# Three engines' unrolled batch loops written as hardware loops, in a transformer block

## The chip, the cores and the metric

The kernel runs on one core of a Trainium2 chip. The metric is the device time of one execution in microseconds (us), from the first to the last instruction with what lies around them; lower is better. The engines are named as in the profile: PE (TensorE), with PEld for its weight loads, DVE (VectorE), ACT (ScalarE), POOL (GpSimd) and SP (SyncE, which only issues transfers). Each runs its own instruction stream, and they meet through semaphores alone.

## The reference

The input is x of 8 batches by 512 tokens by 256 channels, float32. For each batch:

```python
mod = silu(c) @ wmod                       # six vectors of 256 for each batch
h = layernorm(x) * (1 + ca) + sa
x = x + ga * attention(h)                  # 16 heads, causal, latent q and k/v, rotary part of 64
h = layernorm(x) * (1 + cb) + sb
x = x + gb * (experts(h) + shared(h))      # 16 experts, top 4, at most 128 tokens each; shared MLP of 352
```

The expert part ranks the tokens of an expert over all eight batches, so it is finished once, behind the last batch.

## The kernel before

Every batch b goes through the same stages, with B = 8 batches, LAST = 7, NPAIR = 8 pairs of heads, and g = 8b + p the number of pair p over all batches.

- **step(p, b, ...)** is attention for one pair. PE makes scores in eight units (`scores`, lines L774 to L776), each followed by a maximum on DVE (`maxima`, L1408) and an exponential on ACT (`exps`, L1153). PE turns the probabilities (`turn_probs`, L795), ACT and DVE copy them out (L1162, L1422), and PE forms the values of the pair before (`values`, L816). The same step projects the query two pairs ahead (`q_latent`, `q_rotary`, L744 to L748); its rotary half goes through DVE (L1391, L1394) and POOL (`query_rotary`, L569 and L573). POOL widens the reciprocal sums (`widen`, L562), and PE spreads them (`spread_sums`, L805). SP moves the finished query with six transfers (`move_query`, L445).
- **middle(b, n, post, pre)** closes batch b and opens batch n = b + 1: output projection, second layernorm (DVE L1604, POOL `root` L540 and L542, DVE L1352), the shared MLP and the router (`turn_router`, L960; `route` on DVE), and the first projections of batch n.
- step 0 of batch n also holds what is left over from batch b: the shared MLP's down projection, the expert ranks (`ranks` on PE, L876 and L878) and the slots (`slots` on DVE, L1551 to L1559). POOL scatters the slots during the steps behind it (L631).

The order is written by hand, engine by engine. Before the change, SP and POOL run their batches in a loop of the hardware (`Fori`), six times, with a register that holds b, and batch 7 behind it as straight code with constants. PE, ACT and DVE have no hardware loop: Python unrolls `batch(b, b + 1, True)`, so that each of their waits compares a semaphore with a constant:

```python
steps(0, True)
for b in range(B - 2):
    batch(b, b + 1, True)
batch(B - 2, LAST, False)
step(NPAIR - 1, LAST, False, False)
middle(LAST, None, True, False)
```

Their `batch` is step 7 of batch b, the middle, step 0 of batch n and steps 1 to 6 of batch n.

A wait can be told from another by `wait_alone(eng, semaphore, value)`: with a constant it is a plain wait; with a register value it copies the value into a register of its own, and the wait stands apart from the instruction behind it. `maxima`, `variances`, `h1_statistics`, two places of `route`, `turn_router`, and most waits of POOL and SP use it. The other waits are plain `wait_ge`. `Chain` counts DVE's and POOL's waits on themselves: `ch.step` issues an instruction and waits for it, against base + n, where the base grows by CHAIN_BATCH = 52 with each batch.

SP's loop holds `batch(b, n, more)`: moves 0 and 1 of batch n, the rows of batch b, moves 2 to 5, `gate_rows(n)` and moves 6 and 7, with the loads of x and of the gates between them.

Of the kernel before, what the change touches and what calls it, by code (L numbers as in the profile page):

```python
# [24 lines left out]
B, S, H = 8, 512, 256  # L25
T = B * S
NT = S // P
LAST = B - 1
# [4 lines left out]
NPAIR = NH // 2  # L33
# [18 lines left out]
HALF = DR // 2  # L52


CHAIN_PROLOGUE, CHAIN_BATCH = 33, 52


MOVES = 6
# [23 lines left out]
def adaln_block(nc, x, wkva, wqnT, wqpe, wkT, wvT, wo, qgam, kgam, sgate, sup, sdown,  # L82
# [7 lines left out]
    def wait_alone(eng, semaphore, value):  # L90

        if not isinstance(value, int):
            value = eng.snap(eng.to_reg(value))
            eng.wait_ge(const_ready, 3)
        eng.wait_ge(semaphore, value)
# [5 lines left out]
    with ExitStack() as ctx:  # L103
        def sb(name, shape, dt=F32):
            return ctx.enter_context(nc.sbuf_tensor(name, shape, dt))
# [63 lines left out]
        base = sb("base", [P, NT, H])  # L169
# [229 lines left out]
        def _(sp):  # L399
# [39 lines left out]
            def store_rows(b):  # L439
                wait_alone(sp, h2_ready, b + 1)  # L440
                sp.dma_start(rows(h2_dram, b)[:, :, 0:H], h2[:]).then_inc(h2_out, 16)
# [5 lines left out]
            def move_query(b, p, fresh=False):  # L447

                g = b * NPAIR + p
                wait_alone(sp, latl_ready, g + 1)  # L450
                if not fresh:
                    wait_alone(sp, s_ps, NU * (g - 1))
                for h in range(2):
                    move(p, 0, 0, h, h * KL, KL)
                wait_alone(sp, pel_ready, g + 1)
                for h in range(2):
                    for half in range(2):
                        move(p, 1, KL + half * HALF, h, half * KL + h * HALF, HALF)
# [7 lines left out]
            def gate_rows(b):  # L466
                sp.dma_start(h2_dram[bass.ts(b, S), H:].unsqueeze(0),
                             mod_dram[bass.ds(b, 1), 3 * H:].unsqueeze(1).to_broadcast([1, S, H])).then_inc(gates_out, 16)
# [4 lines left out]
                sp.dma_start(x_in[:], rows(xr, n)).then_inc(x_landed, 16)  # L473

            def batch(b, n, more):
                for p in range(2):
                    move_query(n, p)
                store_rows(b)
                move_query(n, 2)
                if more:  # L480
                    load_x(n + 1)
                move_query(n, 3)
                store_batch(b)
                move_query(n, 4)
                load_modb(n)
                move_query(n, 5)
                gate_rows(n)
                for p in range(6, NPAIR):
                    move_query(n, p)

            for p in range(NPAIR):
                move_query(0, p, p < 2)
                if p == 2:
                    load_x(1)
            gate_rows(0)
            with sp.Fori(0, B - 2) as b:
                batch(b, b + 1, True)
            batch(B - 2, LAST, False)
            sp.wait_ge(scattered, LAST * NT * TOPK * 16)
            sp.dma_start(tab[:], tab_dram.rearrange("(p e) c -> p e c", p=P)).then_inc(tab_landed, 16)  # L500
            store_rows(B - 1)
# [204 lines left out]
        def _(pe):  # L706
# [113 lines left out]
            def step(p, b, first, more):  # L820

                g = b * NPAIR + p
                last = p == NPAIR - 1
                if p < NPAIR - 2:
                    q_rotary(p + 2, g + 2)
                elif not last:
                    pe.wait_ge(turned_ready, (b + 1) * NPAIR)
                    pe.wait_ge(oT_ready, g)  # L830
                    output(1, PEBANK, range(0, 3))
                else:
                    if more:
                        turn_h1(b + 1, 1, LATBANK)
                    pe.wait_ge(oT_ready, g)
                    output(1, PEBANK, (NPAIR - 3,))
                if first and more:
                    pe.wait_ge(mid_ready, 3 * b)
                    shared_down(0)
                scores(b, p, first, (3, 4))  # L840
                if p < NPAIR - 2:
                    q_latent(p + 2, g + 2)
                elif not last:
                    output(1, PEBANK, range(3, NPAIR - 3))
                else:
                    if more:
                        pe.wait_ge(hT_ready, 2 * (b + 2))
                    else:
                        pe.wait_ge(latl_ready, (b + 1) * NPAIR)
                    output(0, LATBANK, range(0, 3))  # L850
                scores(b, p, first, (5, 6, 7))
                if not first:
                    values(g - 1, b)
                if first and more:
                    shared_down(1)
                    pe.wait_ge(gated_ready, 2 * b - 1)
                turn_probs(g, first, (0, 1))
                if last:
                    output(0, LATBANK, range(3, NPAIR - 2))
                turn_probs(g, first, (2, 3))  # L860
                if p == NPAIR - 2 and more:
                    pe.wait_ge(latl_ready, (b + 1) * NPAIR)
                    turn_h1(b + 1, 0, LATBANK)
                turn_probs(g, first, (4, 5))
                spread_sums(g)
                if not last:
                    scores(b, p + 1, False, (0, 1, 2))
                if first and more:
                    pe.wait_ge(gated_ready, 2 * b)
                    ranks(b - 1)  # L870
# [165 lines left out]
                    shared_down(0)  # L1036
                    shared_down(1)

            def steps(b, more):

                for p in range(1, NPAIR - 1):
                    step(p, b, False, more)

            def batch(b, n, more):
                step(NPAIR - 1, b, False, True)
                middle(b, n, True, True)
                step(0, n, True, True)
                steps(n, more)

            pe.wait_ge(const_ready, 3)  # L1050
            turn_h1(0, 0, 6)
# [4 lines left out]
            absorb_query(0, range(NH // 2, NH)).then_inc(wabs_ps, 1)  # L1056
            middle(0, 0, False, True)
            step(0, 0, True, False)
            steps(0, True)
            for b in range(B - 2):  # L1060
                batch(b, b + 1, True)
            batch(B - 2, LAST, False)
            step(NPAIR - 1, LAST, False, False)
            middle(LAST, None, True, False)
            pe.wait_ge(gated_ready, 2 * B)

# [61 lines left out]
        def _(act):  # L1128
# [43 lines left out]
            def step(p, b, more):  # L1172
                g = b * NPAIR + p
                if p == NPAIR - 1 and more:
                    turned_h1(b + 1, LATBANK, 1)
                exps(g, (3, 4))
                if 0 < p < NPAIR - 2:
                    latent_high(b, p + 2)
                exps(g, (5, 6, 7))
                group_out(g, 0)  # L1180
                group_out(g, 1)
                if p == 0:
                    latent_high(b, p + 2)
                group_out(g, 2)
                if p < NPAIR - 2:
                    rotary_high(b, p + 2)
                elif p == NPAIR - 2 and more:
                    turned_h1(b + 1, LATBANK, 0)
                group_out(g, 4)
                sums_out(g)  # L1190
                if p < NPAIR - 1:
                    exps(g + 1, (0, 1, 2))

            def steps(b, more):
                for p in range(NPAIR - 1):
                    step(p, b, more)

            def batch(b, n, more):
                step(NPAIR - 1, b, True)
                middle(b, n, True, True)  # L1200
                steps(n, more)

            def tanh_gate(b, k, m, bank):

# [84 lines left out]
            turned_h1(0, PEBANK, 1)  # L1289
            query_high(0)  # L1290
            middle(0, 0, False, True)
            steps(0, True)
            for b in range(B - 2):
                batch(b, b + 1, True)
            batch(B - 2, LAST, False)
            step(NPAIR - 1, LAST, False)
            middle(LAST, None, True, False)


# [43 lines left out]
        def _(dve):  # L1343
            ch = Chain(dve, dve_chain)
# [337 lines left out]
                        gated(b, 1)  # L1682
                        same_tokens()

            def steps(b, more):

                for p in range(1, NPAIR - 1):
                    step(p, b, False, more)

            def batch(b, n, more):  # L1690

                ch.base, ch.n = CHAIN_PROLOGUE + b * CHAIN_BATCH, 0
                step(NPAIR - 1, b, False, True)
                middle(b, n, True, True)
                step(0, n, True, True)
                steps(n, more)

            dve.wait_ge(const_ready, 3)
            h1_statistics(0, 0)
# [36 lines left out]
            dve.wait_ge(wk_in, 6 * 16)  # L1736
            middle(0, 0, False, True)
            step(0, 0, True, False)
            steps(0, True)
            assert ch.n == CHAIN_PROLOGUE, ch.n  # L1740
            for b in range(B - 2):
                batch(b, b + 1, True)
                assert ch.n == CHAIN_BATCH, ch.n
            batch(B - 2, LAST, False)
            step(NPAIR - 1, LAST, False, False)
            middle(LAST, None, True, False)


# [91 lines left out]
```

## Time and profile before

| what | value |
|---|---|
| time, median of 3 runs | 1192.8 us (1192.75 to 1193.1) |
| the profiled execution: its time | 1192.75 us |
| its span, first to last instruction | 1190.9 us |
| instructions in the trace | 20543 |
| PE busy | 1108.2 us, 93% |
| DVE busy | 780.3 us, 66% |
| ACT busy | 628.1 us, 53% |
| POOL busy | 477.9 us, 40% |
| mean granted clock of TensorE | 0.981 |

The span is one execution. Busy time counts data instructions only: a wait, a branch and an instruction on registers show up as idle time of the engine, or not at all where the engine still works on what was issued before. Seven batches of about 132 us each fill most of the span; a prologue goes before and the experts come behind.

### The profile page before, as it was taken

The page shows a single profiled execution, that of the slowest core. Times are in us where ns is not written, and L with a number is a line of the kernel's source. Part 1 is how long each engine was busy: PE and PEld are TensorE (multiplying, and loading weights), DVE is VectorE, ACT ScalarE, POOL GpSimd, SP SyncE. Part 2 cuts the span into 40 slices and gives each one's busy share as a digit, 9 for nine tenths or more (in the row PEclk, how much of TensorE's full clock was granted, in tenths as well). Part 3 has the DMA queues.
Part 4 walks back from the last instruction along what each step waited for, and adds up shares of the span by engine and source line. Part 5 has one row for each costly group of instructions (what it writes and reads, how often), then busy time and mean ns, then how long its engine had stood idle before and what let it go on. Part 6 is the DMA issues. An engine that isn't in the chain of part 4 may idle for free.

```text
span 1190.9 us, 20543 instructions
## 1 busy us (share of the span) xinstructions
PE 1108.2 (93%) x6444; PEld 862.2 (72%) x6444; DVE 780.3 (66%) x2404; ACT 628.1 (53%) x1840; POOL 477.9 (40%) x524
## 2 busy tenths in 40 slices
PE   6699999999999999999999999999999999998792
PEld 3488777877688767877687768887688768885471
DVE  3567658774787568775777568775777378764541
ACT  2367635765377535764377625763476626762120
POOL 1223114651455324650455234641555234532364
PEclk8899999999999999999999999999999999999896
DMA  9353404450345104540345114530354114530893
GB/s 303 119 123 77 85 1 121 128 125 1 89 107 142 37 18 124 131 100 1 88 116 133 36 34 109 146 85 1 89 139 115 33 40 107 133 78 19 252 227 37
DMA packets 87551, 114.62 MB, mean 96 GB/s; under 512 B 16346, under 2 KB 51096, under 8 KB 87456
## 3 DMA queue, kind: packets, MB, share of 16 engines
q1 hardware_dynamic: 68416, 98.56, 32.8%
q0 software_dynamic: 7168, 6.20, 2.7%
q10 hardware_dynamic: 11872, 8.65, 2.6%
q8 instruction: 53, 0.87, 0.3%
q14 instruction: 42, 0.34, 0.1%
HBM read 35.56 MB, written 15.11 MB: 43 GB/s over the span
## 4 chain that ended last, share of the span: by engine, by line
PE 62%; DVE 16%; ACT 5%; issue 5%; POOL 5%; DMA 3%; SPq 2%; ACTq 1%; POOLq 0%; DVEq 0%
PE PS L816 11%; PE PS L795 9%; PE PS L776 5%; PE PS L775 5%; PE PS L774 5%; PE PS L974 3%; DVE probs L1408 3%; PE PS L945 3%; PE PS L805 2%; PE PS L924 2%; PE PS L926 2%; PE PS L744 2%; PE PS L746 2%; PE PS L745 2%; PE PS L748 2%
## 5 line engine op out<-in xcount | busy, mean ns | idle before, releaser
L1153 ACT ACTIVATE probs<-probs,nmax 128x512 f32<-128x512 f32 (+3 forms) x512 | 283.3, 554 | 170.7 <-DVE nmax L1408 167.8
L1408 DVE CUSTOM_DVE_ANT_0 probs<-PS,cmask 128x512 f32<-128x512 f32 (+3 forms) x512 | 229.3, 487 | 90.8 <-PE PS L776 90.6
L774 PE MATMUL PS<-kTh,qT 128*128 128x512 f32 (+3 forms) x512 | 177.0, 346 | 5.2 <-DMA qT<-qstage 5.2
L1162 ACT ACTIVATE pT<-PS 128x384 f32<-128x384 f32 (+3 forms) x320 | 125.3, 454 | 80.6 <-PE PS L795 80.6
L776 PE MATMUL PS<-kTh,qT 128*128 128x512 f32 (+3 forms) x512 | 165.8, 324 | 0.0
L775 PE MATMUL PS<-kTl,qT 128*128 128x512 f32 (+3 forms) x512 | 165.3, 323 | 0.0
L569 POOL TENSOR_TENSOR qr<-qr 128x512 f32<-128x512 f32 x64 | 81.5, 1274 | 206.5 <-DVE qr L1394 206.3
L795 PE MATMUL PS<-ident,probs 128*128 128x128 f32 x1280 | 158.4, 275 | 5.7 <-DVE nmax L1408 3.3
L795 PEld LDWEIGHTS PS<-ident,probs 128*128 128x128 f32 x1280 | 139.6, 140 | 19.8 <-issue 14.4
L816 PE MATMUL PS<-pT,kmat 128*64 128x512 f32 (+3 forms) x1024 | 152.0, 439 | 0.3 <-issue 0.3
L631 POOL DMA_INDIRECT tab_dram<-entry,slot x112 | 111.6, 996 | 33.1 <-issue 27.3
L945 PE MATMUL PS<-wvo,oT 128*128 128x256 f32 x512 | 121.1, 382 | 3.3 <-ACT hT L1215 3.3
L816 PEld LDWEIGHTS PS<-pT,kmat 128*64 128x64 f32 x1024 | 68.0, 136 | 76.0 <-issue 62.4
L1422 DVE COPY pT<-PS 128x512 f32<-128x512 f32 (+2 forms) x192 | 81.3, 464 | 63.2 <-PE PS L795 63.2
L573 POOL TENSOR_TENSOR qstage<-qr,qstage 128x512 fp32r<-128x512 f32 x64 | 82.5, 1289 | 75.9 <-ACT qstage L1148 75.9
L774 PEld LDWEIGHTS PS<-kTh,qT 128*128 128x128 f32 x512 | 97.0, 189 | 17.4 <-issue 7.2
L945 PEld LDWEIGHTS PS<-wvo,oT 128*128 128x128 f32 x512 | 93.0, 190 | 19.5 <-ACT hT L1215 6.3
L775 PEld LDWEIGHTS PS<-kTl,qT 128*128 128x128 f32 x512 | 97.0, 190 | 8.6 <-issue 1.7
L776 PEld LDWEIGHTS PS<-kTh,qT 128*128 128x128 f32 x512 | 97.0, 189 | 5.4
L1153 ACT ACTIVATION_READ_ACCUMULATOR probs<-probs,nmax 128x1 f32 x512 | 95.5, 186 | 0.0
L1394 DVE TENSOR_TENSOR qr<-PS,sinT_sb 64x512 f32<-64x512 f32 x128 | 88.1, 688 | 2.6
L1431 DVE TENSOR_TENSOR oT<-PS,th 128x512 f32<-128x512 f32 x64 | 44.0, 688 | 59.9 <-PE PS L816 59.9
(254 smaller groups left out, 1808.7 us busy)
## 6 DMA issues: line engine op xcount, KB each, us to landing
qT<-qstage SPq DMA_DIRECT2D x128, 256.0 KB
qT<-qstage SPq DMA_DIRECT2D x256, 128.0 KB
x_in<-in_x SPq DMA_DIRECT2D x8, 512.0 KB, 4.0
modb<-mod_dram SPq DMA_DIRECT2D x8, 512.0 KB, 4.6
h_dram<-mod_dram SPq DMA_DIRECT2D x8, 512.0 KB, 9.3
h_dram<-h SPq DMA_DIRECT2D x8, 512.0 KB, 3.3
out<-base SPq DMA_DIRECT2D x8, 512.0 KB, 3.5
pT<-in_wo SPq DMA_DIRECT2D x1, 2048.0 KB, 10.9
```

What stands on the lines that cost most here:

```text
L573: pool.tensor_tensor(qstage[slot][:, 3, :], qr[:, 0, :], qstage[slot][:, 2, :].bitcast(F32), ALU.subtract).then_inc(pel_ready, 1)
L631: pool.indirect_dma_start(tab_dram[:, :], bass.IndirectOffsetOnAxis(ap=slot[:, j:j + 1], axis=0), entry[:, j, :], None, bounds_check=NE * ...
L774: pe.matmul(PS[:, bank, 0:n], qh, kTh[:, 0:n], start=True, stop=False)
L775: pe.matmul(PS[:, bank, 0:n], qh, kTl[:, 0:n], start=False, stop=False)
L776: pe.matmul(PS[:, bank, 0:n], ql, kTh[:, 0:n], start=False, stop=True).then_inc(s_ps, 1)
L795: mm = pe.transpose(PS[:, bank, col:col + P], probs[:, UO[u] + j * P:UO[u] + (j + 1) * P], ident[:])
L816: mm = pe.matmul(PS[h * KL:(h + 1) * KL, OBANK, j * P:S], kmat[:, j, 0:KL], pT[:, h, j, j * P:S], start=j == 0, stop=j == NT - 1)
L945: mm = pe.matmul(PS[:, bank, 0:H], oT[:, p, bass.ts(t, P)], wvo[:, p, :], start=p == 0, stop=p == NPAIR - 1)
L1153: act.activation(probs[:, UO[u]:UO[u] + UW[u]], probs[:, UO[u]:UO[u] + UW[u]], ACT.Exp, scale=-1.0, bias=nmax[:, u:u + 1], accum_out=psums ...
L1162: cp = act.activation(pT[:, h, 0:i + 1, bass.ts(i, P)], PS[:, bank, col:col + UW[u]].rearrange("p (j q) -> p j q", q=P), ACT.Copy)
L1394: return dve.tensor_tensor(qr[to:to + KL, 1, :], PS[frm:frm + KL, PEBANK, :], sinT_sb[frm:frm + KL, :], ALU.mult)
L1408: dve.tensor_tensor_reduce(out=probs[:, UO[u]:UO[u] + UW[u]], in0=PS[:, SBANK[u], 0:UW[u]], in1=cmask[:, S - UW[u]:S], scale=-1.0, scalar= ...
```

## The change

PE, ACT and DVE now run their batches in a hardware loop of seven rounds, `Fori(0, LAST)`, and the cut is elsewhere: a round is steps 1 to 7 of batch b, the middle, and step 0 of batch b + 1. So the code jumps back between step 0 and step 1. Steps 1 to 7 of batch 7 and its middle stand behind the loop. b is a register in the loop, so every wait that depends on b compares with a register, and DVE's chain base is worked out from it. SP's loop keeps its six rounds but is cut behind move 4; with that `gate_rows(0)` is issued between moves 5 and 6 of batch 0 instead of behind move 7, and `gate_rows(LAST)` behind move 7 of batch 7 instead of between moves 5 and 6. POOL is as before. No data instruction is added or removed on any engine, and apart from those two transfers none changes its place in its engine's order.

```diff
-CHAIN_PROLOGUE, CHAIN_BATCH = 33, 52
+CHAIN_PROLOGUE, CHAIN_BATCH = 29, 52
...
             def batch(b, n, more):
+                for p in range(5, NPAIR):
+                    move_query(b, p)
+                    if p == 5:
+                        gate_rows(b)
                 for p in range(2):
                     move_query(n, p)
...
                 move_query(n, 4)
                 load_modb(n)
-                move_query(n, 5)
-                gate_rows(n)
-                for p in range(6, NPAIR):
-                    move_query(n, p)
-
-            for p in range(NPAIR):
+
+            for p in range(5):
                 move_query(0, p, p < 2)
                 if p == 2:
                     load_x(1)
-            gate_rows(0)
             with sp.Fori(0, B - 2) as b:
                 batch(b, b + 1, True)
             batch(B - 2, LAST, False)
+            for p in range(5, NPAIR):
+                move_query(LAST, p)
+            gate_rows(LAST)
...
-            steps(0, True)
-            for b in range(B - 2):
-                batch(b, b + 1, True)
-            batch(B - 2, LAST, False)
-            step(NPAIR - 1, LAST, False, False)
+            with pe.Fori(0, LAST) as b:
+                pairs(b, True)
+                middle(b, b + 1, True, True)
+                step(0, b + 1, True, True)
+            pairs(LAST, False)
             middle(LAST, None, True, False)
...
-            steps(0, True)
-            for b in range(B - 2):
-                batch(b, b + 1, True)
-            batch(B - 2, LAST, False)
-            step(NPAIR - 1, LAST, False)
+            step(0, 0, False)
+            with act.Fori(0, LAST) as b:
+                pairs(b, True)
+                middle(b, b + 1, True, True)
+                step(0, b + 1, True)
+            pairs(LAST, False)
             middle(LAST, None, True, False)
...
-            steps(0, True)
             assert ch.n == CHAIN_PROLOGUE, ch.n
-            for b in range(B - 2):
-                batch(b, b + 1, True)
+            with dve.Fori(0, LAST) as b:
+                pairs(b, CHAIN_PROLOGUE + b * CHAIN_BATCH, True)
+                middle(b, b + 1, True, True)
+                step(0, b + 1, True, True)
                 assert ch.n == CHAIN_BATCH, ch.n
-            batch(B - 2, LAST, False)
-            step(NPAIR - 1, LAST, False, False)
+            pairs(LAST, CHAIN_PROLOGUE + LAST * CHAIN_BATCH, False)
             middle(LAST, None, True, False)
```

`pairs(b, ...)` is steps 1 to 7 of batch b on the three engines.

## Rows read from the trace of the kernel before

**Rows 1.** The page's first part: busy us (share of the span) and instructions.
```profile
span 1190.9 us, 20543 instructions
PE 1108.2 (93%) x6444; PEld 862.2 (72%) x6444; DVE 780.3 (66%) x2404; ACT 628.1 (53%) x1840; POOL 477.9 (40%) x524
```

**Rows 2.** Busy time by stretch: stretch, length, busy (x instructions), clock.
```profile
core 0: us, PE busy (x) PEld busy (x) DVE busy (x) ACT busy (x) POOL busy (x), PEclk, DMA share, GB/s
367.95:379.10 11.15, 11.15 (x77) 9.18 (x75) 8.32 (x26) 8.09 (x25) 6.09 (x6) 1.00 0.50 117
...
282.00:414.00 132.00, 128.61 (x763) 100.94 (x763) 92.24 (x289) 75.52 (x224) 56.06 (x61) 1.00 0.34 85
```

**Rows 3.** Waits of PE from 282 to 1080 us: total us, times, longest.
```profile
PE PS L912 <- DVE h L1352: 4.9, 6, 0.9
...
PE PS L816 <- issue: 0.3, 1, 0.3
```

**Rows 4.** The pair of 356 to 369 us: start us, us, engine, line.
```profile
366.34 0.60 POOL L562 COPY mid<-prec 128x512 f32<-128x512 f32 x1
367.51 0.60 PE L805 MATMUL PS<-ident,mid 128*128 128x128 f32 x4
```

**Rows 5.** Around the coming jump, between step 0 and step 1.
```profile
466.48 0.53 ACT L1162 ACTIVATE pT<-PS 128x384 f32<-128x384 f32 x1
...
467.24 0.34 PE L774 MATMUL PS<-kTh,qT 128*128 128x384 f32 x1
...
468.18 0.19 PE L878 MATMUL PS<-beforeb,onesb 128*128 128x64 bf16 x1
468.21 0.48 PE L744 MATMUL PS<-ql0h,wq0h 128*128 128x512 f32 x1
...
470.43 0.18 DVE L1559 CAST slot<-slotf 128x16 uint32<-128x16 f32 x1
470.52 0.28 DVE L1408 CUSTOM_DVE_ANT_0 probs<-PS,cmask 128x128 f32<-128x128 f32 x1
...
472.13 0.29 PE L774 MATMUL PS<-kTh,qT 128*128 128x256 f32 x1
```

**Rows 6.** DMA queues (packets, MB, share of 16 engines), and issues by size and landing.
```profile
q8 instruction: 53, 0.87, 0.3%
q14 instruction: 42, 0.34, 0.1%
x_in<-in_x SPq DMA_DIRECT2D x8, 512.0 KB, 4.0
h_dram<-mod_dram SPq DMA_DIRECT2D x8, 512.0 KB, 9.3
kg_sb<-in_kgam SPq DMA_DIRECT2D x1, 32.0 KB, 4.8
```

**Rows 7.** POOL in its loop and, from 951 us, in straight code.
```profile
459.86 1.31 POOL L603 TENSOR_TENSOR before<-before,mask 128x16 f32<-128x16 f32 x4
...
554.17 0.25 POOL L540 TENSOR_SCALAR ssq<-ssq 128x8 f32<-128x8 f32 x1 [9.14 <-ACT sq L1238]
554.50 1.67 POOL L542 TENSOR_TENSOR ssq<-ssq,mhalf 128x8 f32<-128x8 f32 x1
...
951.40 0.25 POOL L540 TENSOR_SCALAR ssq<-ssq 128x8 f32<-128x8 f32 x1 [9.07 <-ACT sq L1238]
951.73 1.67 POOL L542 TENSOR_TENSOR ssq<-ssq,mhalf 128x8 f32<-128x8 f32 x1
...
989.18 1.12 POOL L603 TENSOR_TENSOR before<-before,mask 128x16 f32<-128x16 f32 x4
```

**Rows 8.** POOL's first gather of the expert part.
```profile
1113.12 1.23 POOL L678 DMA_INDIRECT x_in<-h_dram,toku  x1 [11.22 <-issue]
```

**Rows 9.** Waits of PE's weight loads from 282 to 1080 us.
```profile
PEld PS L795 <- issue: 10.9, 47, 0.8
...
PEld PS L960 <- issue: 4.6, 6, 0.8
```

More of the change, by code:

```diff
@@ L1037, in middle, with pairs @@
                     shared_down(1)
-            def steps(b, more):
-                for p in range(1, NPAIR - 1):
+            def pairs(b, more):
+                for p in range(1, NPAIR):
                     step(p, b, False, more)
[L1044 to L1048, printed above, removed]
             pe.wait_ge(const_ready, 3)
@@ L1192, in step, with pairs @@
                     exps(g + 1, (0, 1, 2))
-            def steps(b, more):
-                for p in range(NPAIR - 1):
+            def pairs(b, more):
+                for p in range(1, NPAIR):
                     step(p, b, more)
[L1198 to L1201, printed above, removed]
             def tanh_gate(b, k, m, bank):
@@ L1683, in middle, with pairs @@
                         same_tokens()
-            def steps(b, more):
-                for p in range(1, NPAIR - 1):
+            def pairs(b, base, more):
+                ch.base, ch.n = base, 0
+                for p in range(1, NPAIR):
                     step(p, b, False, more)
[L1690 to L1696, printed above, removed]
             dve.wait_ge(const_ready, 3)
```

## The prediction, made before the changed kernel was run

> **What bounds the kernel now.** I read the page's first part for the shares [rows 1], then the busy time by stretch [rows 2], then who keeps PE waiting [rows 3], then the timeline of one pair [rows 4] and of the place where the new code will jump back [rows 5]. The reader is to see that PE is the bound. In a pair in the steady part PE is busy all of its 11.15 us, DVE for 8.32 and ACT for 8.09 [rows 2]. Over a batch PE is busy 128.61 of 132.00 us, so some 3.4 us of a batch are idle, in the middle. Eight groups of waits make them up, from DVE's normalised rows (4.9 us in six batches) down to 0.3 us in all that no engine explains [rows 3]. So PE does not starve for code in the unrolled version, which leaves little for a loop to win. The second thing to see is how much room the other engines have within a pair: POOL's widened sums end at 366.94 and PE takes them up at 367.51 [rows 4]. That is 0.57 us, the tightest margin that I found; DVE's units, rotary part and POOL lie on the way to it.
>
> **The change, part by part.** No data instruction is added or removed. So the sum has two kinds of term: what a jump back costs, and what a wait against a register costs.
>
> *The jumps.* Seven rounds make six jumps back on each of PE, ACT and DVE; the seventh runs on into the code behind. The trace has jumps already, five on POOL and five on SP, with short bodies. POOL's first instruction of a round comes after 9.14 us of idleness in the loop and after 9.07 in straight code [rows 7]: whatever the jump costs is hidden in that idle time. Instruction fetch is visible as two queues: q8 moves 53 packets of 16.4 KB, q14 42 packets of 8.1 KB [rows 6]. PE's 12,888 instructions [rows 1] make 0.87 MB at 67.5 bytes each, so q8 is PE's. At that rate DVE and ACT, with 4244 instructions, take 0.29 MB, 35 of q14's 42 packets; the 7 left are no more than the code of POOL and SP needs once. So short bodies were not fetched again at their jumps, where one packet a jump would have been ten more.
>
> The new bodies are longer. PE's round is 763 + 763 of its 12,888 instructions [rows 1, 2], 6.3 packets of 53. DVE's is 289 of 4244 and ACT's 224, at least 2.4 and 1.9 packets at 8.1 KB each (67.5 bytes), and more with the instructions that work out registers. No row shows a jump over such a distance. From below its price is nothing, if the target is still in the engine. From above it is a fetch of the target, with nothing queued in the engine to cover it: at most the 4.8 us that the small load of kg_sb took [rows 6]. I take a fetch, because a body of over six packets is far from POOL's, which is one or two, and price it by the nearest load: x_in lands after 4.0 us with 32 KB on each of 16 engines, two packets' worth. A packet of q8 takes 0.3% of 16 engines' 1190.9 us over 53, or 1.08 us. So 4.0 - 2 x 1.08 + 1.08 = 2.9 us for one block.
>
> What of it is covered? The last wait in front of PE's jump that binds is that for ACT's copy, over at 467.01; PE resumes at 467.24 and has work until L744 at 468.21 [rows 5]. The issuing side can lead by something between 0 and 1.0 us; I take 0.4, so PE loses 2.5 us. What is queued behind PE's jump is step 1's projection (L744 to L748) and its scores, and DVE waits for those. DVE jumps behind `slots`, at about 470.5, and needs its next code for unit 3's maximum (470.52 now). With 2.9 us it has it at 473.4 and is done at 473.7; PE needs that maximum for unit 6 at 472.13 + 2.5 = 474.6. So DVE's jump hides behind PE's, and ACT's, which comes before both are done, too. Six jumps at 2.5 us: **15.0 us**.
>
> The Trainium skill ("Runtime: NRT & Kernel Launch", section "Instruction fetch mechanics") says that fetch ahead is purely sequential, and that a taken branch out of the current window waits for a DMA fetch of its target. [...]
>
> *The waits.* Two prices can be read from POOL, whose last batch has constants where the six before have registers. A plain wait against a register costs nothing: from L540 to L542 it is 0.33 us both ways [rows 7]. A `wait_alone` costs 0.07 us where the engine is idle at it: 9.14 against 9.07 us of idleness; and four chained ones take 1.31 against 1.12 us [rows 7], 0.06 each if the three inside are counted. Both rows are POOL's. DVE may be slower at it, so I bound the price at 0 and 0.15 (twice) and take 0.07. Where do such waits lie on the path of the end? In a pair they must come through the 0.57 us: unit 5's maximum is the only one at which DVE has been idle for PE, units 6 and 7 come behind it under 0.4 to 0.6 us of DVE work, so the margin shrinks to about 0.5, and the pair stays at 11.15. In the middle and step 0 there is no such cover: two in `variances`, two in `route`, one in `turn_router`, and three of `maxima`. Eight at 0.07 in each of seven batches: **3.9 us**. If the pair's cover were gone, each 0.1 us in a pair would cost 0.1 x 49 = 4.9 us more.
>
> *SP.* The cut alone moves nothing. `gate_rows(0)` goes between two moves of queries, as it does in the other batches, where the pair takes 11.15 us all the same [rows 2]. `gate_rows(LAST)` is issued some 15 us later and lands in 9.3 [rows 6], long before POOL's first gather at 1113.12 [rows 8]. **0**, by cover of that gap.
>
> Sum: 15.0 + 3.9 = 18.9 us on the profiled execution's 1192.75 us, which is 0.05 below the median: 1211.7.
>
> **The rivals.**
>
> *The target is still there.* Then a jump costs a branch, and only the waits are left: 1192.75 + 3.9 = about 1197. For it: the jumps of POOL and SP caused no fetch [rows 6]. Against it: these bodies are many times longer. It decides at PE: where q8's packets fall to about 53 - 6 x 6.3 = 15. A case in between has PE's target there and DVE's not: DVE is then 2.3 us late (8.1 KB at half the packet time), keeps PE waiting about 1.7, and six of those give 1207.
> The Trainium skill ("Advanced Engine Details and Errata", section "ISA Cache") gives 32 KB of instruction store and 128 KB on TensorE; by it PE's 103 KB would fit, and this rival would win. Its section "Control Flow Timing" has about 0.11 us for a compare and branch, an estimate of 0.7 us for six.
>
> *The pairs slip.* DVE has 26 data instructions in a pair [rows 2] and some twenty waits, each now with register work. If that costs more than the 0.57 us of room [rows 4], PE waits in every pair: at 0.3 us over, 49 pairs make 15 us more, 1227. From 0.57 us added in a pair it decides. Against it: DVE and ACT are idle for some 2.8 and 3.1 us of a pair, and the plain register wait was free on POOL.
>
> *It gets faster.* The unrolled code has to be streamed, and PE's weight loads show idle time put down to issue: 4.6 us at L960 in six batches, up to 0.8 each [rows 9]. If those were waits for code and a held loop had none, and if the fetches were none either, 7 x 0.8 = 5.6 us would go and the waits' 3.9 come: 1191.0. Decided where PE's idle time for "issue" is above 0.56 us a batch. Against it: PE itself shows 0.3 us in six batches [rows 3]; the weight loads' idle time lies under running matmuls.
>
> **How the numbers follow.** I give the forecast 0.62, with its own range from a jump at 0.7 us (a packet's time alone, less the cover) to one at 4.4: 1201 to 1223. The held target, with the case in between, gets 0.22, the slipping pairs 0.11, faster 0.05. The range that leaves out no more than 2 in 10 goes from 1195 to 1230. A difference of 0.2%, 2.4 us, is about what a measurement of this kernel can tell from no change. Of the held target's 0.22, some 0.05 lie within it, the rest is slower: faster 0.05, same 0.05, slower 0.90.
>
> **What would show it.** Right: q8's and q14's packet counts about as before or higher, in spite of the shorter code; once a round, between L878 and the next L744, an idle stretch of PE of 2 to 3 us; pairs at 11.15 us; PE's busy time unchanged; the middle longer by about 0.5 us. Wrong: no gap there, and q8 at some 15 packets (held), or pairs above 11.15 us (slip). It would also be wrong if the jumps of DVE or ACT are longer than PE's and then show as waits of PE for L1408 or L1153 in step 1.

## The result and the profile after

| | before | after |
|---|---|---|
| median | 1192.95 us (1192.75 to 1193.18, 4 runs) | 1227.53 us (1223.66 to 1228.07, 4 runs) |
| ratio, 95% interval | | 1.0289, 1.0271 to 1.0307 |
| profiled execution | 1192.75 us | 1228.22 us |
| mean granted clock of TensorE | 0.981 | 0.967 |

The change costs 34.6 us. That is slower, as forecast, but almost twice the 18.9 us of the sum. It lies above the 1201 to 1223 us of the forecast itself and inside the wide range of 1195 to 1230. The page's first part of the changed kernel answers to [rows 1]:

```profile
span 1226.0 us, 23471 instructions
PE 1127.5 (92%) x6444; PEld 867.9 (71%) x6444; DVE 783.1 (64%) x2404; ACT 628.2 (51%) x1840; POOL 478.0 (39%) x524
```

The span is 35.1 us longer. PE has the same 6444 matmuls, but it is busy for 1127.5 us instead of 1108.2. So the growth is in two halves: 19.3 us more of busy time, and 98.5 - 82.7 = 15.8 us more of idle time. The prediction had idle time alone.

The busy time by stretch, of the second batch and of a pair, as in [rows 2], and then of two stretches behind the second jump back:

```profile
289.60:426.89 137.29, 131.33 (x763) 101.46 (x763) 92.61 (x291) 75.64 (x223) 56.10 (x61) 0.99 0.33 81
357.00:368.00 11.00, 11.00 (x75) 9.00 (x74) 8.23 (x26) 8.10 (x24) 8.42 (x8) 1.00 0.57 143
343.00:348.00 5.00, 2.40 (x12) 1.78 (x10) 1.11 (x6) 0.33 (x3) 0.00 (x0) 1.00 0.94 256
348.50:354.00 5.50, 5.41 (x29) 2.89 (x29) 3.96 (x13) 3.02 (x10) 1.82 (x2) 0.69 0.00 1
```

(Length, then busy us of PE, PEld, DVE, ACT and POOL, the granted clock, the DMA share and GB/s.) A pair still keeps PE busy throughout. The damage is in one place. From 343 to 348 us PE works for 2.40 of 5.00 us, and right behind it PE is busy, but at a granted clock of 0.69, a mixture of its two levels (1.2 GHz would show as 0.50, 2.4 GHz as 1.00). Before, the whole batch ran at 1.00.

The timeline around that jump answers to [rows 5] (start us, length us, engine, line; in brackets the idle time before it and what ended it):

```profile
341.19 0.19 PE L880 MATMUL PS<-beforeb,onesb 128*128 128x64 bf16 x1
341.22 0.47 PE L746 MATMUL PS<-ql0h,wq0h 128*128 128x512 f32 x1
...
343.56 0.17 DVE L1551 CAST slot<-slotf 128x16 uint32<-128x16 f32 x1
...
344.95 0.34 PE L778 MATMUL PS<-kTh,qT 128*128 128x384 f32 x1
...
347.54 0.29 DVE L1400 CUSTOM_DVE_ANT_0 probs<-PS,cmask 128x128 f32<-128x128 f32 x1 [3.80 <-issue]
...
347.88 0.40 ACT L1149 ACTIVATE probs<-probs,nmax 128x128 f32<-128x128 f32 x1 [4.67 <-DVE nmax L1400]
347.90 0.38 PE L776 MATMUL PS<-kTh,qT 128*128 128x256 f32 x1 [2.60 <-DVE nmax L1400]
...
348.61 0.19 PEld L776 LDWEIGHTS PS<-kTh,qT 128*128 128x128 f32 x1 [0.30 <-DVE nmax L1400]
...
349.09 4.03 PE L818 MATMUL PS<-pT,kmat 128*64 128x512 f32 x16
```

PE jumps between L880 and L746 without any gap. DVE jumps behind L1551. Where its next maximum followed within 0.1 us [rows 5], it now comes 3.8 us later, and what ended the idle time is "issue": nothing that the profile shows, neither data nor a semaphore. In that gap, from 343.73 to 347.54 us, the queue of DVE's instructions moved two packets:

```profile
q14 instruction: 2, 0.02, 1.1%
```

PE has work for a while, then waits 2.60 us for that maximum. For unit 7 its weight load waits another 0.30 us, for DVE's next maximum. Behind that the sixteen matmuls of the values take 4.03 us.

The waits of PE from 150 to 1110 us (total us, times, longest) answer to [rows 3]:

```profile
PE PS L776 <- DVE nmax L1400: 16.1, 6, 2.8
PE PS L914 <- DVE h L1344: 5.5, 7, 0.9
```

and those of DVE:

```profile
DVE probs L1400 <- issue: 23.3, 6, 4.0
```

Six jumps, 3.9 us each on DVE, of which 2.7 reach PE. The 16.1 us are as much as the whole growth of PE's idle time, 15.8. The margin of [rows 4] is still there, since the sums that POOL finishes at 366.01 are taken up at 366.46:

```profile
365.40 0.61 POOL L564 COPY mid<-prec 128x512 f32<-128x512 f32 x1
...
366.46 0.60 PE L807 MATMUL PS<-ident,mid 128*128 128x128 f32 x4
```

The queues that carry instructions answer to [rows 6]:

```profile
q14 instruction: 84, 0.69, 0.2%
q8 instruction: 16, 0.26, 0.1%
```

q8, PE's, fell from 53 packets to 16: PE's body was fetched once and kept. From 188 to 1034 us q8 moves no packet at all, where it moved 41 before. q14, that of the other engines, doubled from 42 to 84: theirs were fetched again and again, although the code is shorter.

The stretch from the second batch's latent projection (L976) to the same work of the last batch spans six rounds. Here are its ends in the timeline of the changed kernel, then in that of the kernel before (L974 there):

```profile
150.97 4.47 PE L976 MATMUL PS<-wkva_sb,hT 128*128 128x320 f32 x16
...
978.69 4.47 PE L976 MATMUL PS<-wkva_sb,hT 128*128 128x320 f32 x16
```

```profile
152.07 4.47 PE L974 MATMUL PS<-wkva_sb,hT 128*128 128x320 f32 x16
...
945.98 4.47 PE L974 MATMUL PS<-wkva_sb,hT 128*128 128x320 f32 x16
```

That is 827.7 us now, and 793.9 us before. So 33.8 of the 35.1 us are made in these six rounds, 5.6 us a round, and the experiments below are read by this distance: with 16.1 us of waits in it, over half is still to be explained.

### The profile page after: what moved, and what is told of

It is laid out like the page before. It is cut to its first block, busy times and chain, and to the rows that moved or that the text cites. A ratio compares the mean times of both kernels' runs of the same rounds, so it can differ in the third digit from the quotient of the medians.

```text
span 1226.0 us, 23471 instructions
## 1 busy us (share of the span) xinstructions
PE 1127.5 (92%) x6444; PEld 867.9 (71%) x6444; DVE 783.1 (64%) x2404; ACT 628.2 (51%) x1840; POOL 478.0 (39%) x524
## 4 chain that ended last, share of the span: by engine, by line
PE 67%; DVE 9%; issue 8%; POOL 5%; ACT 4%; ACTq 2%; DMA 2%; SPq 2%; DVEq 0%; POOLq 0%
PE PS L818 11%; PE PS L797 9%; PE PS L776 6%; PE PS L778 6%; PE PS L777 6%; PE PS L955 3%; PE PS L976 3%; PE PS L947 3%; PE PS L807 2%; PE PS L926 2%; PE PS L928 2%; PE PS L746 2%; PE PS L747 2%; PE PS L748 2%; PE PS L750 2%
## 5 line engine op out<-in xcount | busy, mean ns | idle before, releaser
L776 PE MATMUL PS<-kTh,qT 128*128 128x512 f32 (+3 forms) x512 | 179.6, 351 | 21.5 <-DVE nmax L1400 16.1
L778 PE MATMUL PS<-kTh,qT 128*128 128x512 f32 (+3 forms) x512 | 167.1, 326 | 0.0
L818 PE MATMUL PS<-pT,kmat 128*64 128x512 f32 (+3 forms) x1024 | 162.3, 461 | 0.3 <-issue 0.3
L818 PEld LDWEIGHTS PS<-pT,kmat 128*64 128x64 f32 x1024 | 71.1, 143 | 83.1 <-issue 69.3
L776 PEld LDWEIGHTS PS<-kTh,qT 128*128 128x128 f32 x512 | 98.0, 191 | 37.4 <-DVE nmax L1400 20.4
```

The costliest lines, as they stand in the source:

```text
L776: pe.matmul(PS[:, bank, 0:n], qh, kTh[:, 0:n], start=True, stop=False)
L778: pe.matmul(PS[:, bank, 0:n], ql, kTh[:, 0:n], start=False, stop=True).then_inc(s_ps, 1)
L818: mm = pe.matmul(PS[h * KL:(h + 1) * KL, OBANK, j * P:S], kmat[:, j, 0:KL], pT[:, h, j, j * P:S], start=j == 0, stop=j == NT - 1)
```

## The experiments

Each starts from the changed kernel, and each ratio is to the kernel before in runs on the same chip (its medians there are 1194.3 to 1195.6 us), with the 95% interval. "L976 to L976" is the distance above: 793.9 us before, 827.7 us in the changed kernel. It is taken from one execution of each kernel.

### 1. No loop on the three engines: the new cut and SP's order alone

```diff
-            with pe.Fori(0, LAST) as b:
+            for b in range(LAST):
```

and the same on ACT and DVE.

> The changed kernel with all three engines unrolled again, so that only SP's new cut of its loop is left. Theory A (only DVE's jump back costs time: its code is fetched anew while nothing covers it, PE waits for unit 3's maximum, and its clock falls behind it): the time is that of the kernel before, 1193 us within 2, with 53 packets on q8 and 42 on q14. Rival B (register waits cost the time on every engine): the same time here. Rival C (SP's cut costs a part): 1195 to 1200 us. So this run decides on C alone.

Measured: 1194.26 us, ratio 1.0003 (0.9993 to 1.0013). L976 to L976 is 946.73 - 152.86 = 793.9 us, q8 moves 53 packets and q14 42, all as before. SP's moved transfers and the place of the cut cost nothing; the whole 34.6 us come from the hardware loops.

### 2. DVE alone in a loop

PE and ACT unrolled as in 1.

> Only DVE in a hardware loop; PE and ACT unrolled with constants. Theory A: about all of the loss is here, 1225 to 1229 us, with six idle stretches of DVE of some 4 us that nothing explains and q14 well above 42 packets. Rival B (each engine's register waits add their share): between, 1205 to 1215 us. Rival D (ACT's jump costs as much and lies behind DVE's): as A, so it needs the next two runs.

Measured: 1225.75 us, ratio 1.0273 (1.0242 to 1.0303), the same as the full change within the intervals. The waits of DVE, then of PE, from 150 to 1110 us, and the queue:

```profile
DVE probs L1400 <- issue: 23.6, 6, 4.2
```

```profile
PE PS L776 <- DVE nmax L1400: 16.3, 6, 3.0
```

```profile
q14 instruction: 65, 0.53, 0.1%
```

One engine's loop brings nearly all of it, with PE's code straight. And looping DVE raises q14 from 42 to 65 packets: its body is fetched again. The first of the six waits, 2.73 us, is not followed by a fall of the clock: it is 1.00 from 212 to 218 us, and that batch is the shortest of the six, 136.0 us against 137.4 to 138.6.

### 3. PE and ACT in loops, DVE straight

```diff
-            with dve.Fori(0, LAST) as b:
+            for b in range(LAST):
```

> PE and ACT in hardware loops, DVE unrolled with constants. Theory A: 1193 to 1195 us, no idle stretch of PE between step 0 and step 1, q8 at 16 packets. Rival B (register waits of PE and ACT cost): 1200 us or more, spread over all pairs. Rival D (ACT's jump fetches its code too and shows once DVE's does not cover it): 1200 to 1215 us, with an idle stretch of ACT in front of unit 3's exponential in step 1.

Measured: 1196.91 us, ratio 1.0016 (1.0004 to 1.0028). q8 moves 15 packets, q14 61:

```profile
q14 instruction: 61, 0.50, 0.1%
q8 instruction: 15, 0.25, 0.1%
```

There is no gap of PE at its jump. This is the other side of experiment 2: the loop of PE, for which the prediction charged 15.0 us, costs with ACT's some 2 us. That is 2 us above the 1193 to 1195 that I expected. L976 to L976 is 947.99 - 153.76 = 794.2 us, 0.3 above straight code, so the rounds themselves hold next to nothing of it.

### 4. ACT alone in a loop

> Only ACT in a hardware loop. Beside the run with PE and ACT it tells whose a difference is; its packets on q14 tell whether ACT's body, some 370 instructions, is fetched again at the jump. Theory A: 1193 to 1195 us; q14 stays near 42 less what the shorter code saves (some 10 packets), if the body is held, and goes to 50 or more if it is not. Rival D: 1200 to 1215 us.

Measured: 1193.25 us, ratio 0.9995 (0.9985 to 1.0004), with q14 at 61 packets against the 42 of experiment 1. A held body would have lowered the number. From 188 to 1034 us alone it is 48 packets against 30, three more a jump. So ACT's body is fetched again, and the time doesn't show it. Its next exponential waits for a maximum of DVE in any case. A stall that the chain of waits does not pass through cost nothing here.

### 5. DVE's loop cut in front of the middle

```diff
-            with dve.Fori(0, LAST) as b:
-                pairs(b, CHAIN_PROLOGUE + b * CHAIN_BATCH, True)
+            pairs(0, CHAIN_PROLOGUE, True)
+            steps_links = ch.n
+            with dve.Fori(0, LAST - 1) as b:
+                ch.base, ch.n = CHAIN_PROLOGUE + steps_links + b * CHAIN_BATCH, 0
                 middle(b, b + 1, True, True)
                 step(0, b + 1, True, True)
+                for p in range(1, NPAIR):
+                    step(p, b + 1, False, True)
```

The last middle and step 0 follow as straight code. The body is as long and is fetched as before, at five jumps instead of six, but the jump now stands where DVE waits up to 6.4 us for the last values of the batch anyway.

> The changed kernel with DVE's loop cut elsewhere: steps 1 to 7 of batch 0 stand in front of it, a round is the middle, step 0 and steps 1 to 7 of the next batch, six rounds, five jumps back. The jump then falls where DVE waits 6.4 us for PE's values (oT of the last pair). PE and ACT as changed. Theory A (the loss is DVE's fetch at the jump, as long as nothing covers it): the idle stretch of some 3.8 us and the fall of PE's clock behind it go, the jump still fetches (q14 about as before, near 80 packets), and the time is 1194 to 1198 us. Rival B (it is the register waits of DVE that cost, or DVE's loop as such): 1215 us or more.

Measured: 1197.19 us, ratio 1.0020 (1.0011 to 1.0030). PE's waits hold no line of L776, and DVE's none of "issue". The queues are those of refetched bodies:

```profile
q14 instruction: 82, 0.66, 0.2%
q8 instruction: 16, 0.26, 0.1%
```

As much code is fetched, 82 packets against 84, and 32 of the 34.6 us are gone, inside the 1194 to 1198 us expected. So it is not the fetch that costs but where DVE does without its instructions.

### 6. DVE's branch back announced

The loop can tell the engine ahead of the branch that it will be taken:

```diff
-            with dve.Fori(0, LAST) as b:
+            with nc.Fori(0, LAST, engines=[mybir.EngineType.DVE], hint_back_edge=True) as b:
```

> The changed kernel with one instruction more at the head of DVE's round, which tells the sequencer where its closing branch will go, so that the target can be fetched ahead. Cut, waits and bodies as changed. Theory A: if the announcement works, DVE's 3.8 us of unexplained idleness at the jump shrinks below 1 us and the time falls to 1195 to 1200 us with the jumps where they are; if it does nothing, 1226 us. Rival B (register waits): 1226 us whichever way.

Measured: 1202.31 us, ratio 1.0059 (1.0044 to 1.0075). The timeline at the second jump:

```profile
341.65 0.29 DVE L1400 CUSTOM_DVE_ANT_0 probs<-PS,cmask 128x128 f32<-128x128 f32 x1 [0.88 <-issue]
...
343.11 0.40 ACT L1149 ACTIVATE probs<-probs,nmax 128x128 f32<-128x128 f32 x1 [2.87 <-DVE nmax L1400]
```

DVE's idle time at a jump falls from 3.9 to 0.88 us, PE no longer waits for that maximum, and four fifths of the loss go. The time is above the 1195 to 1200 us that I expected. That the stall is a fetch of the target fits once more, since only one instruction was added, which says early where the branch goes. q14 is hardly lower:

```profile
q14 instruction: 79, 0.65, 0.2%
```

But ACT now starts 1.2 us behind the maximum that it needs (read out at 341.95), as its own jump is not announced. Is that the rest?

### 7. PE alone in a loop, two batches in a round

```diff
-            with pe.Fori(0, LAST) as b:
+            def round_of(b):
...
+            with pe.Fori(0, LAST - 1, 2) as b:
+                round_of(b)
+                round_of(b + 1)
+            round_of(LAST - 1)
```

A body of 12.6 packets' worth instead of 6.3, and two jumps instead of six.

> Only PE in a hardware loop, with two batches in a round (three rounds, two jumps back, then batch 6 as straight code), DVE and ACT unrolled. PE's body is twice as long, some 200 KB where the changed kernel's is 100. Theory A with a store that holds a body up to a size: now PE's target is gone at the jump, q8 moves more than the code once, and PE stands idle at its own jump by some 2 to 4 us, twice: 1197 to 1204 us. Rival E (PE's jumps cost nothing at any length): 1193 us, and no idle stretch.

Measured: 1206.59 us, ratio 1.0101 (1.0085 to 1.0118). PE's instruction queue:

```profile
q8 instruction: 58, 0.95, 0.3%
```

Its waits from 150 to 1110 us:

```profile
PE PS L746 <- issue: 5.8, 2, 3.1
```

The timeline at the first jump, and the busy time around it:

```profile
335.22 0.19 PE L880 MATMUL PS<-beforeb,onesb 128*128 128x64 bf16 x1
338.50 0.49 PE L746 MATMUL PS<-ql0h,wq0h 128*128 128x512 f32 x1 [3.08 <-issue]
```

```profile
335.00:338.50 3.50, 0.42 (x6) 0.26 (x5) 2.53 (x12) 1.90 (x6) 0.04 (x1) 1.00 0.74 177
338.50:342.00 3.50, 3.50 (x11) 2.94 (x12) 0.30 (x2) 0.49 (x2) 0.00 (x0) 0.59 0.68 147
```

The time is above the 1197 to 1204 us of my expectation. But this is the mechanism that the prediction had for PE, at its place: between L880 and L746 PE stands still for 2.9 us on average, which is the size taken from x_in's landing. It needs a body twice as long. With 6.3 packets (103 KB) PE holds its loop, with 12.6 (207 KB) it fetches it again, 58 packets. The batches with a jump are 4.8 and 5.2 us longer than those without, though PE was idle for only 2.9 us: the granted clock is 0.59 behind the gap, a loss that my expectation left out.

The Trainium skill ("Advanced Engine Details and Errata", section "ISA Cache") gives TensorE 128 KB of instruction store; a body of 103 KB that is kept and one of 207 KB that is not agree with it.

### 8. DVE with two batches in a round, the rest as changed

The edit of 7 on DVE, so two jumps of DVE.

> The changed kernel with two batches in a round of DVE's loop: two jumps back instead of six, the same register waits in six of the batches. Theory A: a third of the loss, 1193 + 11 = 1204 us, within 3, with two idle stretches of DVE of about 4 us. Rival B (register waits): about the whole loss, 1222 us or more.

Measured: 1205.53 us, ratio 1.0091 (1.0076 to 1.0107). DVE's waits from 150 to 1110 us:

```profile
DVE probs L1400 <- issue: 7.9, 2, 4.0
```

The two moments in the timeline at which PE goes on:

```profile
343.55 0.39 PE L776 MATMUL PS<-kTh,qT 128*128 128x256 f32 x1 [2.67 <-DVE nmax L1400]
344.75 2.38 PE L818 MATMUL PS<-pT,kmat 128*64 128x512 f32 x16
...
611.94 0.50 PE L776 MATMUL PS<-kTh,qT 128*128 128x256 f32 x1 [2.83 <-DVE nmax L1400]
613.49 3.34 PE L818 MATMUL PS<-pT,kmat 128*64 128x512 f32 x16
```

The same place in the straight code of experiment 1:

```profile
340.78 0.29 PE L776 MATMUL PS<-kTh,qT 128*128 128x256 f32 x1
...
341.52 2.38 PE L818 MATMUL PS<-pT,kmat 128*64 128x512 f32 x16
```

The busy time behind each of the two moments:

```profile
343.50:350.00 6.50, 6.35 (x47) 4.67 (x48) 5.62 (x16) 5.51 (x17) 2.01 (x3) 1.00 0.06 22
611.90:618.00 6.10, 6.06 (x33) 3.93 (x34) 4.60 (x13) 3.81 (x13) 1.82 (x2) 0.72 0.04 12
```

The cost goes with the number of jumps: two cost about 11 us, six 34.6. And this run holds the two cases side by side. Both waits are about as long. Behind the first the clock stays at 1.00 and the values take 2.38 us; the distance from L976 to L976 over that batch is 420.82 - 285.05 = 135.8 us. Behind the second the clock is 0.72, the values take 3.34 us, and the distance is 690.96 - 553.26 = 137.7 us. Batches without a jump take 132.4 us. But the second of the two batches is half a microsecond longer than its neighbours in straight code too (132.7 against 132.2 us in experiment 1). So a jump costs 3.4 us without a fall of the clock and about 4.8 us with this one.

The 3.4 us are more than the wait of 2.67. Unit 7 of the scores needs DVE's next maximum, which is late as well: from unit 6 to the values PE takes 344.75 - 343.55 = 1.20 us, and 341.52 - 340.78 = 0.74 us in the straight code. That is 0.46 us a jump behind the wait.

### 9. The branches of DVE and ACT announced

> As the kernel with DVE's branch announced at the head of the round, and ACT's announced as well. In the run before, with DVE's jump at 0.9 us, ACT itself came 2.9 us late to its first exponential behind the jump, 1.2 us behind DVE's maximum. Theory A (each engine's jump costs its own fetch, and what counts is the one that ends last against the next need): ACT's late start goes, and the time falls from 1202 to 1196 to 1199 us. Rival (ACT's late start has no effect on the end, what is left are DVE's 0.9 us and the register waits): 1202 us.

Measured: 1201.74 us, ratio 1.0064 (1.0044 to 1.0083). The timeline at the second jump, and the queue:

```profile
342.51 0.29 DVE L1400 CUSTOM_DVE_ANT_0 probs<-PS,cmask 128x128 f32<-128x128 f32 x1 [0.89 <-issue]
...
342.85 0.40 ACT L1149 ACTIVATE probs<-probs,nmax 128x128 f32<-128x128 f32 x1 [1.75 <-DVE nmax L1400]
```

```profile
q14 instruction: 49, 0.40, 0.1%
```

ACT's late start is gone (342.85, right behind the maximum) and the time is that of experiment 6. My expectation missed: ACT's 1.2 us were not on the path. L976 to L976 is 797.8 us, 3.9 above straight code; the register waits (next) make up 1.6 of it. DVE's 0.9 us make unit 7 late here too: from unit 6 (343.04) to the values (344.07) PE takes 1.03 us instead of 0.74, which makes 1.7 in six jumps. What else is in the 0.6% lies outside the six rounds and is not settled.

The packets bear on ACT's body. Against experiment 6 only ACT's branch is changed, and q14 falls from 79 packets to 49. These thirty are five a jump, as much as ACT's refetches can be. So ACT's body, announced, is hardly fetched again, if at all, although it is no shorter than before.

### 10. DVE alone in a loop, cut in front of the middle

Experiment 5 with PE and ACT unrolled. What is left is the price of DVE's waits against registers.

> Only DVE in a hardware loop, cut in front of the middle where its jump is covered; PE and ACT unrolled with constants. It is the price of DVE's register waits alone. Theory A: 0.1% to 0.2% over the kernel before, most of the 2 us that the covered cut shows with all three engines in loops, as a longer distance between batches. Rival: that rest is PE's and ACT's, and this run is within 0.05% of before.

Measured: 1196.72 us, ratio 1.0019 (1.0005 to 1.0032). L976 to L976 is 948.19 - 152.67 = 795.5 us, 1.6 above straight code, or 0.27 us a batch. The 3.9 us that the prediction charged for register waits in seven batches are about 2.

### 11. PE alone in a loop, one batch in a round

> Only PE in a hardware loop with its jump where the changed kernel has it, DVE and ACT unrolled. PE's body stays in its store, so no fetch: q8 at 15 or 16 packets, no idle stretch of PE that nothing explains. Theory A: within 0.1% of the kernel before. Rival: PE's register waits are the 0.16% that PE and ACT showed together, 1.0016 or more.

Measured: 1196.70 us, ratio 1.0016 (1.0000 to 1.0032). No jump shows as a gap, and q8 is at 15 packets. The interval ends at 1. L976 to L976 is 948.28 - 153.81 = 794.5 us, so of the 0.16% (1.9 us) 0.6 us lie in the six rounds with the jumps. The rest is in front of them or behind, where executions differ by more than that. So neither the rival nor nothing at all is shown, but in this execution PE's jumps cost at most 0.1 us each.

### 12. The changed kernel with PE kept busy while DVE fetches

In step 1 of each looped round PE does eleven extra matmuls in front of units 6 and 7, where it waits otherwise. They stand behind a wait for DVE's slots. Their product is used by nothing; the rest is computed as before.

```diff
-                scores(b, p, first, (5, 6, 7))
+                scores(b, p, first, (5,))
+                if p == 1 and not isinstance(b, int):
+                    pe.wait_ge(slot_ready, b + 1)
+                    for k in range(11):
+                        pe.matmul(PS[:, OBANK, :], kTh[:, 0:P], kTh[:], start=True, stop=True)
+                scores(b, p, first, (6, 7))
```

> The changed kernel with eleven matmuls more on PE in step 1 of each round, 0.23 us each, some 2.5 us, into a bank that the values overwrite behind them; their product is used by nothing. They stand where PE waits for DVE's code to arrive (between units 5 and 6), so DVE's jump and its 3.8 us stay as they are, and only PE's idleness of 2.7 us is filled. They cost their 2.5 us in round 0, in front of which there is no jump. Theory F (over half of the loss is PE's clock, which falls behind each idle stretch; PE's busy time rose by 19.3 us for the same instructions): the granted clock behind the jumps stays at 1.00 and the time is 1208 to 1214 us, though PE works more. Rival G (the clock's fall is repaid elsewhere or the rise of busy time is not on the path; the loss is the stall alone): 1227 to 1231 us.

Measured: 1220.20 us, ratio 1.0209 (1.0191 to 1.0227). The timeline at the second jump, and the busy time around it:

```profile
347.84 2.69 PE L857 MATMUL PS<-kTh 128*128 128x512 f32 x11
...
350.21 0.29 DVE L1405 CUSTOM_DVE_ANT_0 probs<-PS,cmask 128x128 f32<-128x128 f32 x1 [3.78 <-issue]
350.56 0.39 PE L776 MATMUL PS<-kTh,qT 128*128 128x256 f32 x1
...
351.76 2.38 PE L818 MATMUL PS<-pT,kmat 128*64 128x512 f32 x16
```

```profile
344.00:360.00 16.00, 15.87 (x97) 12.52 (x95) 10.45 (x35) 9.47 (x29) 5.00 (x4) 1.00 0.44 110
```

DVE's stall is as long as ever, 3.78 us, and the scores of unit 6 come no sooner for it. But PE's clock stays at 1.00 and the values are back at 2.38 us. With 77 matmuls more, 17.7 us of work, the kernel is 0.8% faster than the changed one. L976 to L976 (L981 here) is 971.26 - 156.18 = 815.1 us: 12.6 us below the 827.7 of the changed kernel, 2.1 us a jump. Batch by batch the changed kernel is longer than this one by 1.5 and 1.6 us where its clock behind the jump was 0.72 over six us, and by 2.6 and 2.7 where it was 0.50 or 0.51. The 1.4 us between the two jumps of experiment 8, with 0.72, are near the first. The two theories had expected 1208 to 1214 us, and 1227 to 1231 us; the result is between them. The clock's fall is real and costs about 12 us, but it is not over half of the loss.

No rolled version that I ran is faster than the kernel before: the best are ACT's loop alone (0.9995, no difference) and the cut of experiment 5 (1.0020).

## Why the prediction was right, and where it was not

**Direction, kind of loss and count: right.** The loss is a fetch of the jump's target with idle time put down to "issue", six times, in step 1 (experiments 1, 2 and 8), but on another engine than the forecast's. That the time fell inside the wide range is in part luck. It is above the forecast's own 1223 us, and between 1223 and 1230 the prediction had only the slipping pairs (1227), which did not come. The Trainium skill's rule that a taken branch out of the current window waits for a DMA fetch ("Runtime: NRT & Kernel Launch", section "Instruction fetch mechanics") is what DVE shows with 3.9 us of idle time, and ACT, as long as its branch is not announced, with 19 packets more.

**"PE's target is fetched": wrong for this body.** PE jumps from L880 to L746 with no gap and q8 falls to 16 packets, the sign that I had named for the held target (15). I argued from length alone: six packets is far from POOL's one or two. For PE length does decide, but it holds six packets and not twelve; experiment 7 found the forecast stall of 2.9 us there. The 15.0 us that I charged to PE are 0.6 us in the six rounds of experiment 11.

**"DVE's jump hides behind PE's": wrong.** With PE's own stall gone nothing covers DVE's. This was the case in between, PE's target there and DVE's not, which I priced at 1207 and gave no chance of its own. Its mechanism is the true one, and both of its terms were too small. DVE is idle for 3.9 us, not 2.3 (my own terms, 4.0 - 2 x 1.08 + 0.54, make 2.4). Which of them is too small no run shows; the landing of a whole small load, 4.8 us [rows 6], was the nearer end. Of that 1.2 us are covered and 2.7 reach PE, 16.1 us in all instead of 10, and unit 7 loses another 0.46 us a jump.

**PE's busy time unchanged: wrong, and the largest term that was missing.** Behind each wait of 2.7 us PE's granted clock was 0.50 to 0.72 over six us. Experiment 12 puts it at 12.6 us in six rounds, experiment 8 at 1.4 us for one jump.

**ACT's jump hidden: right** (experiment 4, with its refetch visible in q14; experiment 9).

**Register waits: right in kind, half the size.** 1.6 to 2 us instead of 3.9 (experiments 5 and 10); the pairs did not slip, the margin on POOL's sums is still 0.45 us [rows 4] and on the chain of waits three pairs take 395.50 - 361.99 = 33.5 us, 11.17 each.

**SP at nothing: right** (experiment 1). **Streaming of unrolled code: no gain to be had.** PE looped and held, with q8 at 15 packets instead of 53, is no faster (experiment 11).

The sum as the runs have it, over the six rounds: 16.1 us of PE's waits, 12.6 of the clock, 1.6 of register waits, 30.3 of 33.8 us. Unit 7's 0.46 us a jump, read at clock 1.00 in experiment 8 and the same in experiment 12 (351.76 - 350.56 = 1.20 us), make 2.8 more. The last 0.7 us stay open. The tail behind the last round is 247.3 us against 244.9. PE is busy there for 208.87 us instead of 206.78, at a granted clock of 0.93 instead of 0.95, which makes up 2.1 of the 2.4 us. No jump lies in it, and the tail ranges from 243.9 to 251.6 us over all kernels measured here, so it is not a cost of the loops that these runs could show.

## What to carry to other kernels

Before a loop is rolled up, ask for each engine by itself whether its body is fetched again at the jump (the packets of its instruction queue tell), and if so, what its next instruction waits for right behind the jump. Put the jump where the engine idles longer than a fetch takes, or announce the branch: about as many fetched packets cost 34.6 us between two busy stretches and 2 us in front of the middle. And where an engine's stall makes PE wait, count what PE's clock loses behind the wait as well as the wait.

## What the runs showed of the hardware

- A jump whose target was fetched: 3.8 to 4.2 us of idle time on DVE, 2.9 on PE. Announced, 0.9 us on DVE.
- PE held a body of 6.3 packets of 16.4 KB and fetched one of 12.6 again.
- ACT's body, not announced, was fetched again (q14 61 packets against 42, experiment 4). Announced, it was hardly fetched again, if at all: q14 moved 49 packets instead of 79. DVE's announcement saved time but few packets, 79 instead of 84. So for ACT it is not the length of the body alone that decides. By an estimate its body is 224 data instructions and 129 others (21453 - 20549 instructions in the trace, over seven rounds), some 24 KB at 67.5 bytes, which leaves waits out that the trace does not list. The Trainium skill ("Advanced Engine Details and Errata", section "ISA Cache") gives 32 KB for the engines other than TensorE. By that figure the body would fit. The announced run agrees with it; in the unannounced one the body was fetched all the same, and why is not shown.
- Idle 2.7 us, PE ran its next six us at a granted clock of 0.50 to 0.72 in all six cases of the changed kernel, but at 1.00 behind one wait of 2.67 us in experiment 8 and one of 2.73 us in experiment 2. What tells them apart is open. With work in place of the wait it stayed at 1.00 (experiment 12).
